# Inverting 32 by 32 unit triangles as two halves of 16 in a gated delta rule kernel

## The edit

Each triangle is treated as two diagonal blocks of 16 and the block that joins them. VectorE inverts both diagonal blocks by row operations, 15 steps in place of 31, taking turns between them; GpSimd no longer takes part. TensorE puts the off-diagonal block in with two products of 32 by 32 per triangle: ScalarE copies the first from PSUM, and VectorE turns the inverse beforehand and adds the second afterwards. This is done for one chunk's triangles (12 instances) at a time, for chunks 0 and 1 ahead of the chunk steps, for 2 to 4 within step 0 and for 5 to 7 within step 1. The triangles' sends and the inverses' loads are shared between the queues of SyncE and ScalarE, and ScalarE multiplies the values by beta, in 96 activations.

```diff
+            def halves(c):
+                def tiles():
+                    for i in range(PER):
+                        for q in range(NQ):
+                            yield c * PER + i, slice(CH * q, CH * q + CH), slice(i * CH, (i + 1) * CH)
+                pe.wait_ge(s["below_ok"], 1)
+                pe.wait_ge(s["tw_ok"], c + 1)
+                if c > 0:
+                    pe.wait_ge(s["nm_ev"], c)
+                for n, r, w in tiles():
+                    mm = pe.matmul(ps[r, 6, w], below[r, n, :], turned_tt[r, n, :], start=True, stop=True)
+                mm.then_inc(s["nm_ok"], 1)
+                pe.wait_ge(s["nm_ev"], c + 1)
+                if c > 0:
+                    pe.wait_ge(s["tt_ok"], c)
+                for n, r, w in tiles():
+                    mm = pe.matmul(ps[r, 7, w], nmid[r, c % 2, n - c * PER, :], tt[r, n, :], start=True, stop=True)
+                mm.then_inc(s["m2_ok"], 1)
...
-                if c == EARLY:
-                    pe.wait_ge(s["inv_r"], 16 * NQ)
+                pe.wait_ge(s["tt_ok"], c + 1)
...
+            halves(0)
+            halves(1)
             for c in range(NC + LN2 + 1):
...
                     deltas(c, 0)
                     deltas(c, 1)
+                    if c < EARLY:
+                        for i in range(BEHIND):
+                            halves(EARLY + BEHIND * c + i)
...
+            send_triangles(act, 2)
             silu_turned(FM - 1)
+            act.wait_ge(s["tq_ev"], 4 * FM)
+            act.wait_ge(s["beta_ok"], 1)
+            for n in range(NT):
+                for h in range(H):
+                    vv = qkv[:, n, 2 * QK + h * DV:2 * QK + (h + 1) * DV]
+                    e = act.activation(vv, vv, ACT.Copy, scale=small["beta"][:, n, h:h + 1])
+            e.then_inc(s["kE_ok"], 1)
+            load_inverses(act, 2)
...
+            def halves(c):
+                act.wait_ge(s["nm_ok"], c + 1)
+                act.copy(nmid[:, c % 2, :, :].rearrange("p i t -> p (i t)"), ps[:, 6, 0:PER * CH]).then_inc(s["nm_ev"], 1)
...
-        first_rows()
-        weighted_values()
...
-            for c in range(POOL_ROWS, CH - 1):
-                rows, cols = c + 1 - POOL_ROWS, CH - 1 - c
...
+            for c in range(HB - 1):
+                rows, cols = c + 1, HB - 1 - c
+                mul = [0, 0]
+                for b in range(2):
+                    o = b * HB
+                    tmp = tmpU[:, b, :, 0:rows * cols].rearrange("p h (j i) -> p h j i", j=rows)
+                    if c > 0:
+                        v.wait_ge(s["dch"], added[b])
+                    v.tensor_tensor(tmp, X[:, :, o + c:o + c + 1, o + c + 1:o + HB].broadcast_to((P, IH, rows, cols)),
+                                    U[:, :, o:o + c + 1, o + c:o + c + 1].broadcast_to((P, IH, rows, cols)),
+                                    ALU.mult).then_inc(s["dch"], 1)
+                    chain[0] += 1
+                    mul[b] = chain[0]
+                for b in range(2):
...
+                    v.wait_ge(s["dch"], mul[b])
+                    v.tensor_tensor(dst, dst, tmp, ALU.add).then_inc(s["dch"], 1)
...
+            v.sem_inc(s["inv_ok"], 1)
+            v.tensor_tensor(below[:, :, :], ltn[:, :, :], off_diag.unsqueeze(1).broadcast_to((P, INST, CH)),
+                            ALU.mult).then_inc(s["below_ok"], 1)
...
+            def turn_inverses(c):
...
+                i = slice(c * PER, (c + 1) * PER)
+                v.transpose(turned_tt[:, i, :], tt[:, i, :]).then_inc(s["tw_ok"], 1)
+
+            def add_halves(c):
+                i = slice(c * PER, (c + 1) * PER)
+                v.wait_ge(s["m2_ok"], c + 1)
+                v.tensor_tensor(tt[:, i, :], tt[:, i, :], ps[:, 7, 0:PER * CH].rearrange("p (i t) -> p i t", t=CH),
+                                ALU.add).then_inc(s["tt_ok"], 1)
...
             for c in range(NC + LN2 + 1):
                 if c < NC:
                     residues(c)
+                if c < EARLY:
+                    for i in range(BEHIND):
+                        turn_inverses(EARLY + BEHIND * c + i)
+                    for i in range(BEHIND):
+                        add_halves(EARLY + BEHIND * c + i)
```

More of the change, by code:

```diff
@@ L45 @@
 EARLY = 2
-POOL_ROWS = 3
+HB = CH // 2
+BEHIND = 3
 EPS = 1e-5
@@ L109 @@
 C_SLOT = C_FULL + MAXT
-C_ALL = C_SLOT + GX + 1
+C_OFF = C_SLOT + GX + 1
+C_ALL = C_OFF + CH
 def constants(np):
@@ L132, in constants @@
     c[:, C_SLOT:C_SLOT + GX + 1] = np.arange(GX + 1) + 0.5
+    c[:, C_OFF:C_OFF + CH] = ((p % CH) < HB)[:, None] & (t >= HB)[None, :]
     return c
@@ L190, in macaron @@
     nstrict = ident[:, C_NST:C_NST + CH]
+    off_diag = ident[:, C_OFF:C_OFF + CH]
     tie = ident[:, C_TIE:C_TIE + E * E]
@@ L299, in macaron @@
     osq = tmpR
-    assert 4 * IH * 256 <= SB
-    tmpU = at("tmpU", TL, [P, IH, 256])
-    tmpP = at("tmpP", TL + SB, [P, IH, POOL_ROWS * CH])
+    tmpU = at("tmpU", XN, [P, 2, IH, HB * HB // 4])
     oh = at("oh", TL + 3 * SB, [P, NG, KO, P], F32R)
@@ L317, in macaron @@
     U = at("U", 16 * KB + SL, [P, IH, CH, CH])
+    below = at("below", 16 * KB, [P, INST, CH])
+    turned_tt = at("turned_tt", 16 * KB + SL, [P, INST, CH])
+    PER = NG * H
+    nmid = at("nmid", TL + 3 * SB, [P, 2, PER, CH])
     S = at("S", 42 * KB, [P, 2, NG, VD])
@@ L363, in macaron @@
         "cum_ok ge_ok rhsd_ok dec_ok kb_ok qk_ok kT_ok qT_ok mask_ok gm_ok gm_ev scaled_ok kE_ok "
-        "u_init row_ok inv_ok "
+        "u_init inv_ok below_ok tw_ok nm_ok nm_ev m2_ok tt_ok "
         "r_ok R_ok d_ok dlt_ok o_ok o_ev su_ok S_ok "
@@ L385, in load_x, with send_triangles, load_inverses @@
                           ).then_inc(s[f"x_in{g}"], 16)
+    def send_triangles(eng, first):
+        done = 0
+        for groups in SENT:
+            n = slice(done * 8, (done + groups) * 8)
+            done += groups
+            eng.wait_ge(s["gm_ev"], done)
+            for q in (first, first + 1):
+                eng.dma_start(tri_out[q, n].rearrange("n s t -> s n t"),
+                              ltn[CH * q:CH * q + CH, n, :]).then_inc(s["tri_w"], 16)
+    def load_inverses(eng, first):
+        eng.wait_ge(s["inv_w"], 16)
+        eng.wait_ge(s["tq_ok"], 4 * FM)
+        for sm, c in (("inv_a", slice(0, EARLY)), ("inv_r", slice(EARLY, NC))):
+            n = slice(c.start * PER, c.stop * PER)
+            for q in (first, first + 1):
+                eng.dma_start(tt[CH * q:CH * q + CH, n, :],
+                              inv_in[q, n].rearrange("n s t -> s n t")).then_inc(s[sm], 16)
     block = ctx.enter_context(nc.Block())
@@ L522, in _ @@
         sorted_tiles(0)
[L524 to L531, removed]
+        send_triangles(sp, 0)
         sp.wait_ge(s["tri_w"], 16 * NQ * len(SENT))
@@ L534, in _ @@
                      tri_out.rearrange("q (n h) s t -> (q n) (h s t)", h=IH)).then_inc(s["tri_r"], 16)
-        sp.wait_ge(s["inv_ok"], 2)
+        sp.wait_ge(s["inv_ok"], 1)
         sp.dma_start(inv_in.rearrange("q (n h) s t -> (q n) (h s t)", h=IH),
                      U[:, :, :, :].rearrange("p h s t -> p (h s t)")).then_inc(s["inv_w"], 16)
[L538 to L545, removed]
+        load_inverses(sp, 0)
         sp.wait_ge(s["inv_r"], 16 * NQ)
@@ L810, in chunk_steps @@
         def chunk_steps():
-            pe.wait_ge(s["inv_a"], 16 * NQ)
             pe.wait_ge(s["gm_ev"], INST // 8)
@@ L1386, in attention @@
                         1.0).then_inc(s["u_init"], 1)
[L1388 to L1412, removed]
         pool.memset(zero[:, :], 0.0).then_inc(s["zero_ok"], 1)
@@ L1794, in triangles @@
             v.wait_ge(s["tri_r"], 16)
-            for c in range(POOL_ROWS, CH - 1):
-                rows, cols = c + 1 - POOL_ROWS, CH - 1 - c
[L1797 to L1805, removed]
+            added = [0, 0]
+            for c in range(HB - 1):
[12 more added lines that the diff above has]
+                for b in range(2):
+                    o = b * HB
+                    tmp = tmpU[:, b, :, 0:rows * cols].rearrange("p h (j i) -> p h j i", j=rows)
+                    dst = U[:, :, o:o + c + 1, o + c + 1:o + HB]
+                    v.wait_ge(s["dch"], mul[b])
+                    v.tensor_tensor(dst, dst, tmp, ALU.add).then_inc(s["dch"], 1)
+                    chain[0] += 1
+                    added[b] = chain[0]
+            v.wait_ge(s["dch"], chain[0])
+            v.sem_inc(s["inv_ok"], 1)
+            v.tensor_tensor(below[:, :, :], ltn[:, :, :], off_diag.unsqueeze(1).broadcast_to((P, INST, CH)),
+                            ALU.mult).then_inc(s["below_ok"], 1)
         def chunk_steps():
@@ L1899, in raw_scores @@
                               ps[:, 3, 0:NG * E].rearrange("p (n e) -> p n e", e=E)).then_inc(s["l2_sc"], 1)
+            def turn_inverses(c):
+                if c == 0:
+                    v.wait_ge(s["inv_a"], 16 * NQ)
+                if c == EARLY:
+                    v.wait_ge(s["inv_r"], 16 * NQ)
+                i = slice(c * PER, (c + 1) * PER)
```

(5 more changed lines are left out.)

## The program it belongs to

```python
def _step(S, xs):
    qt, kt, vt, gt, bt = xs
    S = S * jnp.exp(gt)[..., None, None]
    pred = jnp.einsum('bhk,bhkv->bhv', kt, S)
    delta = (vt - pred) * bt[..., None]
    S = S + jnp.einsum('bhk,bhv->bhkv', kt, delta)
    return (S, jnp.einsum('bhk,bhkv->bhv', qt, S))
...
x = x + 0.5 * _L0_ffn_ref(_layernorm(x, axis=-1), ...)
x = x + _L0_attn_ref(_layernorm(x, axis=-1), ...)
x = x + 0.5 * _L0_ffn_ref(_layernorm(x, axis=-1), ...)
```

## Where the time went without the edit

| What | Before |
|---|---|
| Median of 3 runs | 735.26 us (732.58 to 736.08) |
| Profiled execution, its own time | 732.49 us |
| Its span | 730.7 us |
| Busy: TensorE, VectorE, ScalarE, GpSimd | 501.8, 476.6, 289.7, 247.0 us |
| First and last start of a `tmpU` row operation on VectorE | 357.3 and 401.3 us |
| First product with `tt` | 414.9 us |
| Granted TensorE clock, 357 to 403 us and 430 to 443 us | 0.50 and 1.00 |

### Its profile

How to read it: one execution, slowest core, us unless ns; L and a number is a source line. 1 busy time by engine, 2 the same in 40 slices (tenths; PEclk the granted TensorE clock), 3 DMA queues, 4 the chain that set the end, 5 groups by cost and what they waited for, 6 DMA issues and landing times.

```text
span 730.7 us, 18631 instructions
## 1 busy us (share of the span) xinstructions
PE 501.8 (69%) x7054; PEld 455.9 (62%) x7054; DVE 476.6 (65%) x1006; ACT 289.7 (40%) x724; POOL 247.0 (34%) x231
## 2 busy tenths in 40 slices
PE   2677999999407999356000267777756779999993
PEld 1266998998305898246000256676745679999993
DVE  4887444476455758999799065767586465446665
ACT  4652454555125789531000011223242425555541
POOL 1558500440461000796398600000005352015135
PEclk9978899999855999688655598989886689999997
DMA  9993566786420000003300814242311225446435
GB/s 227 311 348 118 178 212 203 221 260 209 147 57 1 1 0 1 0 2 64 112 0 0 158 34 127 64 132 70 88 60 64 80 95 157 126 122 204 138 97 165
DMA packets 87114, 85.03 MB, mean 116 GB/s; under 512 B 34948, under 2 KB 79412, under 8 KB 86772
## 3 DMA queue, kind: packets, MB, share of 16 engines
q1 hardware_dynamic: 71936, 54.77, 26.8%
q0 software_dynamic: 6144, 16.79, 7.4%
q10 hardware_dynamic: 8948, 12.28, 5.3%
HBM read 42.35 MB, written 41.45 MB: 115 GB/s over the span
## 4 chain that ended last, share of the span: by engine, by line
PE 51%; DVE 13%; POOL 11%; DMA 9%; issue 8%; SPq 5%; ACT 3%; POOLq 0%; DVEq 0%; ACTq 0%
PE ps L377 11%; PE ps L378 11%; PE ps L379 11%; PE ps L631 3%; DMA xin<-sorted_x 3%; PE ps L668 3%; POOL U L1407 3%; POOL tmpP L1401 3%; DMA sorted_x<-zero 2%; POOL yg L1322 2%; PE ps L871 2%; PE ps L858 2%; DVE ysum L1668 2%; POOL sorted_x L1309 2%; SPq L406 2%
## 5 line engine op out<-in xcount | busy, mean ns | idle before, releaser
L1309 POOL DMA_INDIRECT sorted_x<-xn,posi x64 | 66.5, 1040 | 179.3 <-DVE posi L1568 154.1
L1322 POOL DMA_INDIRECT yg<-sorted_y,posi x64 | 61.2, 957 | 176.2 <-DMA sorted_y<-ysb 142.9
L1587 DVE TENSOR_TENSOR a<-sil,ps 128x176 f32<-128x176 f32 x124 | 41.5, 335 | 107.4 <-ACT sil L1036 107.4
L377 PE MATMUL ps<-w2h,al 88*128 (+1 forms) x248 | 82.0, 331 | 1.0 <-DVE al L1600 1.0
L1036 ACT ACTIVATE sil<-ps 128x176 f32<-128x176 f32 x124 | 39.4, 317 | 104.5 <-PE ps L379 104.3
L377 PE MATMUL ps<-w13h,xl 128*128 (+1 forms) x216 | 72.1, 334 | 4.5 <-issue 3.9
L378 PE MATMUL ps<-w2l,ah 88*128 (+1 forms) x248 | 71.2, 287 | 0.0
L378 PE MATMUL ps<-w13l,xh 128*128 (+1 forms) x216 | 71.2, 329 | 0.0
L379 PE MATMUL ps<-w13h,xh 128*128 (+1 forms) x216 | 71.0, 329 | 0.0
L379 PE MATMUL ps<-w2h,ah 88*128 (+1 forms) x248 | 70.9, 286 | 0.0
L858 PE MATMUL ps<-R,tt 32*32 32x64 f32 x768 | 15.4, 227 | 73.3 <-DVE R L1817 68.7
(11 more groups left out here) (232 smaller groups left out, 1411.5 us busy)
## 6 DMA issues: line engine op xcount, KB each, us to landing
xin<-sorted_x SPq DMA_DIRECT2D x92, 128.0 KB, 2.4
sorted_y<-ysb SPq DMA_DIRECT2D x92, 128.0 KB, 1.9
sorted_x<-zero SPq DMA_DIRECT2D x8, 736.0 KB, 13.8
kept_w13h<-w13h ACTq DMA_DIRECT2D x18, 176.0 KB
kept_w13l<-w13l ACTq DMA_DIRECT2D x18, 176.0 KB
w13l<-kept_w13l SPq DMA_DIRECT2D x18, 176.0 KB, 2.7
w13h<-kept_w13h SPq DMA_DIRECT2D x18, 176.0 KB, 3.7
r<-in_L_ffn_w_dram SPq DMA_DIRECT2D x16, 176.0 KB, 5.4
```

What stands on the lines that cost most here:

```text
L377: pe.matmul(dst, ll, rh, start=start, stop=False, **kw)
L1309: pool.indirect_dma_start(sorted_x[g][:, :], bass.IndirectOffsetOnAxis(ap=ffn[f]["posi"][:, g, n * TOP + k:n * TOP + k + 1], axis=0), rows ...
L1322: pool.indirect_dma_start(t["yg"][:, slot % GR, :], None, sorted_y[g][:, :], bass.IndirectOffsetOnAxis(ap=ffn[f]["posi"][:, g, n * TOP + k ...
L1587: v.tensor_tensor(t["a"][:, q % 2, :], t["sil"][:, q % 2, :], ps[:, q % 2, HID:UP], ALU.mult).then_inc(s["a_ok"], 1)
```

## Timing with the edit

Run time went up by 1.7%.

The kernel became slower: 743.24 us in the median of 4 runs (740.61 to 749.44) against 735.67 (732.58 to 740.67). The medians lie 7.6 us apart; the ratio estimated from all runs is 1.0166, with a 95% interval from 1.0106 to 1.0225, which is about 12 us (8 to 17).

What follows compares the result with a forecast made beforehand. The prediction took the inversion alone to bound the time before the first chunk step. The first inverse some 27 us sooner, less 22 us of added work, leaves 5: 730 us forecast, 721 to 741 in 8 cases of 10.

Steps and rivals of the forecast that it cites:

- Where the time was bound: Between the triangles' arrival and the first chunk step: only the inversion moves the end, beta's multiplication holding the first product; 57.6 us in all.
- The inversion's gain: Inversion on VectorE: two halves need 60 operations with 16,320 elements per partition, 23 us against 46.6; about 25 us removed.
- The sends over two queues: Before the inversion: spreading the triangle sends over two queues brings its start about 1.8 us forward.
- The round trip back: After the inversion: the inverses' way through memory, write to landed loads, about 8.5 us, with no wait for beta.
- The joining: Before chunk 0 and inside chunks 0 and 1: eight times transpose, products, copy, products and addition add 22 us.
- a stall or two: TensorE stalls allowed for within the added work before and inside chunks 0 and 1, included in its 22 us.
- The strongest way to the other side: In the added products: 1.47 us stalls every hundred-odd, clock low; added work 33 us, kernel about 741 us; slower had 0.24.

## Review

### Why the prediction was wrong

The main cause of the slowdown is that the joining puts 1,536 matmuls and 1,536 weight loads on a TensorE that in the chunk steps gets its instructions in blocks of 256, one about every 3.7 us, and waits for them. Twelve more blocks at that pace are 44 us; the way from the first product to the second state update (the stretch) became 45.7 us longer, more than the 33.7 us that the shorter inversion gained. With the joining left out the kernel took 705.8 us; with a twelfth of its instructions and the same columns it took 717.8 us, against 743.24 for the change.

- **Where the time was bound.** The forecast said that only the inversion held the end there, and that beta stood behind it. That held: the shorter inversion moved the first product 32.9 us forward (38.2 in the profile, less the 5.3 us by which that execution was ahead already), nearly all of the inversion's gain.
- **The inversion's gain, 25 us.** Mis-sized, on the low side. It counted 16,320 elements per partition, from 192 instances of four triangles and so six in each partition. There are 96 instances, and three in each: the first row operation before has 84 elements, one row of 28 in three triangles. So it is 8,160. The inversion took 12.9 us where 23 were forecast, and gained 33.7. Two halves taking turns do hide the fixed time: 12.9 us less 8,160 times 1.05 ns leaves 0.07 us for each of the 60 operations, half of the 0.14 seen before.
- **The sends over two queues, 1.8 us.** Nothing came of it in the end: from the last multiplication of `dec` to the first row operation it took 11.7 us after and 11.5 before. The last store did leave 1.6 us sooner, as fewer issues stood ahead of it, but it took 3.7 us to land where it had taken 2.2, and the load of `X` took 0.3 longer. The inverses' loads on two queues may have cost something as well: the pause that fell under them was 3.93 us, where before, with all loads on one queue, it had been 1.35. Neither was tried alone.
- **The round trip back, 8.5 us.** The first loads were issued 6.0 us after the write, and the transposes began 4.9 us later: 10.9 us. ScalarE's multiplications by beta took 23.0 us and were done at 367.2, before these loads, so they cost nothing on the path.
- **The joining, 22 us.** This is the step that failed, and it turned the sign: it took 45.7. The forecast's terms are about 14 us of products (four sets of 48 cold at 1.4 us, twelve warm at 0.7), 6 of copies and hand-overs, and 2 of stalls. The products came to 24.2 us. The forecast had read a set off a row of 94 records as 94 products and halved its time; in that row each product already stands as two records, so a set is 96 records. The cold price was nearly right by luck (1.55 us measured), since that row's products stream 64 columns and the joining's 32; the warm one was half of what came (1.30 for 94 records at 431.84, with the clock still at 0.50, and 1.28 for 92 before at 1.00). Second, and larger, it allowed "a stall or two" where 16.0 us of additional pauses came. Copies, hand-overs and the first addition were 5.5 us, as forecast.
- **The strongest way to the other side.** It named this mechanism, pauses of 1.47 us at every hundred-odd added products with a low clock in between, and put the kernel at 741 us. The mechanism is what happened; that 741 lies near 743.24 is in part luck, because the rival priced the added work at 33 us where 45.7 came, and the gain at 27 us where 32.9 came. A pause came at every 64 products, not every hundred-odd. The pauses at 426.54, 430.00 and 433.45 us were in the trace before, in steps in which TensorE waited for nothing else; they should have been taken as the price of every 128 records, in the sum and not as a rival.

The instruction queue carried 12 packets and 0.2 MB more, and 3,072 TensorE instructions in 12 packets are 256 each, the 128 matmuls and 128 weight loads between two pauses. The packets' times in the traces show more than the counts. In the kernel after, packets of that queue ended at 396.10, 400.00, 403.54 and 407.49 us, and pauses at 397.40, 401.34, 404.95 and 408.83; in all six traces every pause of the stretch ended 1.2 to 1.6 us after a packet did. From the end of the second pause of the stretch to that of the last, 14 blocks on, a block came every 3.69 us in the kernel after, every 3.69 with a quarter of the columns, and every 3.63 without the wait for the copy. So the pauses are waits for these packets, by their times and counts; no run delayed or hurried a packet alone. The Trainium skill, "Runtime: NRT & Kernel Launch", section "Instruction fetch mechanics", says that an engine's instructions are refilled in blocks of 256 by a DMA queue of the sequencer's own; the packets and the pauses agree with that block. The same section of the Trainium skill calls the cost of crossing a block mostly hidden; here it is not, with 16.0 us of pauses at twelve more blocks, and the measurement decides.

### What to carry to other kernels

Before work is moved to TensorE as many small products, count the records, two for a float32 product and as many weight loads, and look in the chain for "issue" pauses at equal counts: where they are there already, expect every added block of 256 instructions to cost its full period, here about 3.7 us for each of the twelve, whether its products stream 8 columns or 32. Narrower products or a removed wait brought nothing here; fewer and wider products did (tried with one stationary block for twelve triangles, which gives other values, so it prices the instructions and is no replacement). And when work leaves a stretch in which one engine is alone, ask where the replacement runs: an engine that idles before the loop can be the bound within it, as TensorE was here.

### What the runs showed of the hardware

- TensorE went on 1.2 to 1.6 us after the end of an instruction packet of 16,384 bytes, at each of its pauses in the stretch and in all six traces, and the packets came about 3.7 us apart. Blocks of 128 small matmuls that run in less than that wait for the next one.
- Matmul records of 8 columns cost about as much as records of 32: 96 took 1.50 us and 96 took 1.55, while 96 of 64 columns took 2.78 us in the kernel after, all at a granted clock of 0.50.
- TensorE's granted clock was 0.59 from 390.5 to 409.4 us in the kernel after, a mean of its two levels, 1.2 and 2.4 GHz, that is mostly the lower; the engine had idled for 35 us before the joining and paused five times in this part. With the wide products, after an idle time of 34 us and with no pause between chunk 0's deltas and the first state update, it was at 2.4 GHz in that part throughout (1.00).
- The pause that falls under the loads of the inverses is the longest of the stretch: 3.93 us in the kernel after, 3.74 without the joining, 5.09 without the wait for the copy and 4.83 with a quarter of the columns, all with the loads on two queues; the others in the stretch of the kernel after were 0.2 to 1.8. The packet that ended it began 3.9 to 4.7 us after the first product in these four, and 2.5 before, with the loads on one queue; it took about 1.6 us in all five.
